# First attention steps among the last batch's items, first gate and fusion among the last turned tiles, parts moved in fewer transfers

**Profile.** How to read it: one execution, slowest core, us unless ns; L and a number is a source line. 1 busy time by engine, 2 the same in 40 slices (tenths; PEclk the granted TensorE clock), 3 DMA queues, 4 the chain that set the end, 5 groups by cost and what they waited for, 6 DMA issues and landing times. The chain is left out here.

```text
span 2176.3 us, 45841 instructions
## 1 busy us (share of the span) xinstructions
PE 1704.6 (78%) x11000; PEld 897.8 (41%) x11000; DVE 1730.8 (80%) x3270; ACT 1591.7 (73%) x3081; POOL 1003.6 (46%) x1965
## 2 busy tenths in 40 slices
PE   5788888873687787887877877877877878788985
PEld 4677777762122222222222222222222222466663
DVE  5345565633899999999999999999999999465640
ACT  2244444432699999999999999999999999433321
POOL 1233333321135556556555555555555555363442
PEclk7799999986699999999999999999999999767865
DMA  3667777674111111111111111111111110135453
GB/s 88 190 174 198 198 197 197 189 202 93 34 29 31 31 28 32 30 28 33 29 29 32 29 30 32 28 31 31 28 32 30 28 32 24 31 116 150 129 147 106
DMA packets 241096, 170.05 MB, mean 78 GB/s; under 512 B 50016, under 2 KB 226248, under 8 KB 241032
## 3 DMA queue, kind: packets, MB, share of 16 engines
q1 hardware_dynamic: 217480, 138.17, 23.0%
q10 hardware_dynamic: 16384, 18.89, 3.7%
q0 software_dynamic: 7168, 12.24, 2.0%
HBM read 117.95 MB, written 51.19 MB: 78 GB/s over the span
## 5 line engine op out<-in xcount | busy, mean ns | idle before, releaser
L1814 DVE TENSOR_REDUCE stat<-ps 128x1 f32<-128x746 f32 x768 | 704.7, 918 | 6.9 <-PE ps L945 6.9
L958 PE MATMUL ps<-parts 99*128 99x373 bf16 (+1 forms) x1536 | 388.1, 334 | 141.6 <-ACT x_t L1258 61.9
L945 PE MATMUL ps<-parts 96*128 96x373 bf16 (+1 forms) x1536 | 390.4, 337 | 136.2 <-ACT rest L1249 59.2
L1258 ACT ACTIVATE x_t<-ps 128x746 f32<-128x746 f32 x384 | 308.2, 803 | 6.3 <-PE ps L958 5.6
L978 PE MATMUL ps<-x_t,v_head 128*17 128x373 f32 (+1 forms) x1536 | 312.4, 485 | 0.0
L945 PEld LDWEIGHTS ps<-parts 96*128 96x128 bf16 (+1 forms) x1536 | 107.5, 110 | 470.3 <-ACT xin L1249 120.3
L958 PEld LDWEIGHTS ps<-parts 99*128 99x128 bf16 (+1 forms) x1536 | 107.3, 109 | 383.6 <-ACT x_t L1258 164.5
L1536 POOL CAST mp<-stat 128x6 bf16<-128x6 f32 x128 | 24.2, 189 | 484.0 <-DVE stat L1814 484.0
L1249 ACT ACTIVATE xin<-ps,stat 128x746 f32<-128x746 f32 x192 | 171.4, 893 | 10.9 <-DVE stat L1814 10.0
L1563 POOL TENSOR_TENSOR stat<-stat,plus_half 128x6 f32<-128x6 f32 x128 | 170.9, 1335 | 14.8 <-POOL mp L1546 6.9
L1820 DVE TENSOR_REDUCE stat<-xin 128x1 f32<-128x746 f32 x192 | 175.3, 913 | 0.0
(11 more groups left out here) (284 smaller groups left out, 3395.7 us busy)
## 6 DMA issues: line engine op xcount, KB each, us to landing
arena<-in_L_ffn_w SPq DMA_DIRECT2D x176, 256.0 KB, 3.7
parts<-parts_dram SPq DMA_DIRECT2D x896, 24.0 KB, 1.7
parts_dram<-parts ACTq DMA_DIRECT2D x256, 72.0 KB, 2.1
ys_dram<-v_all SPq DMA_DIRECT2D x40, 256.0 KB, 2.2
parts<-parts_dram SPq DMA_DIRECT2D x128, 72.0 KB, 1.8
max_dram<-mp_t SPq DMA_DIRECT2D x512, 1.1 KB
v_all<-xs_dram SPq DMA_DIRECT2D x8, 832.0 KB, 6.3
parts<-parts_dram SPq DMA_DIRECT2D x128, 48.0 KB, 1.7
```

The source lines that it names most:

```text
L945: last = nc.tensor.matmul(ps[0:m, 2 * (t % 2) + r, 0:W], q_st[slot][0:SK, c0:c0 + m], k_st[slot][0:SK, r * PITCH:r * PITCH + W], start=Tru ...
L958: last = nc.tensor.matmul(ps[0:m, 4 + r, 0:W], k_st[slot][0:STACK, c0:c0 + m], q_st[slot][0:STACK, r * PITCH:r * PITCH + W], start=True, s ...
L1258: nc.scalar.activation(e_ring[n_slot(slot, t)][:, :, 0:W], ps[:, 4:6, 0:W], ACT.Exp, scale=0.5).then_inc(s["t_exp"], 1)
L1814: nc.vector.tensor_reduce(stat[slot][:, 0, t:t + 1], ps[:, 2 * (t % 2):2 * (t % 2) + 2, 0:W], XY_AXES, ALU.max, negate=True).then_inc(s["n ...
```

**Starting point.**

| what | value |
| --- | --- |
| time, median of 3 | 2187.79 us (2181.93 to 2189.34) |
| the profiled execution's own time | 2178.13 us, span 2176.3 us |
| mean granted TensorE clock | 0.915 of full speed |
| busy over the span | PE 78%, DVE 80%, ACT 73%, POOL 46% |
| tile row maximum on DVE (L1814) | 768 instructions, 918 ns each, 6.9 us idle ahead of them |
| stores of parts (L1220) | 256 transfers of 72 KB on ACT's queue, 2.1 us to landing |
| loads of stacks (L694, L697) | 896 of 24 KB, 128 of 72 KB, 128 of 48 KB on SP's queue, 1.7 to 1.8 us |

**Computes.**

```python
h = relu(conv5(x))                                         # layer 0, token mixing
n = layernorm(h); h = h + mean(n Wv) + n (theta(n)^T n Wv) / (L sqrt(d))
h = h + top1_moe6(layernorm(h))                            # 6 experts, 128 -> 512 -> 128, capacity never reached
n = layernorm(h)                                           # layer 1, attention with 8 heads of 16
attn1 = softmax(q1 k1^T / 4); attn2 = softmax(q2 k2^T / 4) # per batch and head, 746 x 746
gate_in = window_stats(attn1), window_stats(attn2)         # mean, std, max, min of windows of 2 rows
alpha = sigmoid(mlp(gate_in))                              # 8 -> 32 -> 16 -> 1
h = h + ((alpha attn1 + (1 - alpha) attn2) v) Wo
h = h + top1_moe16(layernorm(h))                           # 16 experts, 128 -> 128, capacity int(1.2 N / 16)
```

**Modification.** BRIDGE places the last items of batches 6 and 7 among the first sixteen row tiles of the attention, on TensorE, ScalarE and VectorE; two runs of the batch stage go. The first five stacks go to other parts of SBUF (the places of the expert weights of layer 1 and of the expert rows of layer 0), so that they can be loaded while parts are still stored. The row of ones in the key stacks is set by transfers, not by VectorE. The parts are laid out in DRAM by channel and go out in one transfer per projection instead of eight; a stack comes in six transfers instead of nine. Bodies 0 and 1 of the attention are written out ahead of TensorE's loop. DRAIN places the gates of batches 0 and 1 and the fusion and output projection of batch 0 among the last twelve turned tiles, and the last window statistics go to a later run.

```diff
@@ -218,6 +219,21 @@
+BRIDGE = {
+    PE: {0: [("qk3", B - 2)], 2: [("v", B - 2)], 11: [("x3t", B - 1)], 12: [("qk0", B - 1), ("qk1", B - 1)],
+         13: [("qk2", B - 1), ("qk3", B - 1)], 14: [("v", B - 1)]},
+    ACTE: {0: [("qk3", B - 2)], 2: [("v", B - 2)], 10: [("x3t", B - 1)], 11: [("qk0", B - 1)],
+           12: [("qk1", B - 1), ("qk2", B - 1)], 13: [("qk3", B - 1)], 14: [("v", B - 1)]},
+    DVE: {1: [("qk3", B - 2)], 7: [("mix", B - 1), ("x3s", B - 1)], 8: [("x3n", B - 1)], 12: [("qk0", B - 1)],
+          13: [("qk1", B - 1)], 14: [("qk2", B - 1)], 15: [("qk3", B - 1)]},
+}
+EARLY = 5
...
@@ -282,10 +298,21 @@
     return [(kind, x, b) for _, kind, x, b in sorted(out, key=lambda item: item[0])]
+DRAIN = {
+    PE: {1: [("gates", "feat", 0)], 2: [("gates", "g1", 0)], 4: [("gates", "g2", 0)], 5: [("gates", "g3", 0)],
+         7: [("gates", "feat", 1)], 8: [("fuse", "fuse", 0)], 9: [("gates", "g1", 1)], 10: [("fuse", "wo", 0)],
+         11: [("gates", "g2", 1)], 12: [("gates", "g3", 1)]},
+    ACTE: {0: [("gates", "feat", 0)], 1: [("gates", "g1", 0)], 3: [("gates", "g2", 0)], 4: [("gates", "g3", 0)],
+           6: [("gates", "feat", 1)], 7: [("fuse", "fuse", 0)], 8: [("gates", "g1", 1)], 10: [("gates", "g2", 1)],
+           11: [("gates", "g3", 1)]},
+}
 def third_part(engine, run):
...
@@ -302,7 +329,7 @@
             return ctx.enter_context(nc.semaphore(name))
-        parts_dram = nc.dram_tensor("parts_dram", (B * H, 4, PARTS, HD, N_ALL), BF16).ap()
...
@@ -423,7 +450,8 @@
         x3_t = sb("x3_t", [P, N_ALL])
         parts = sb("parts", [P, 4, PARTS, N_ALL], BF16)
         rest = sb("rest", [P, N_ALL])
-        full = [rest[:, :], h_acc[:, :, :].rearrange("p t c -> p (t c)")]
+        split_rest = sb("split_rest", [P, N_ALL])
+        full = [split_rest[:, :], h_acc[:, :, :].rearrange("p t c -> p (t c)")]
         h_all = sb("h_all", [P, B, NT * C])
...
@@ -502,6 +530,22 @@
         stacks = parts[0:STACK, :, :, :].rearrange("p n a c -> p (n a) c")
         q_st = [stacks[:, i, :] for i in range(SLOTS)]
         k_st = [stacks[:, SLOTS + i, :] for i in range(SLOTS)]
+        def early(at, n):
+            a = arena[0:STACK, at:at + n * N_ALL].bitcast(BF16).rearrange("p (k c) -> p k c", c=N_ALL)
+            return [a[:, i, :] for i in range(2 * n)], a[SHIFT0:STACK, 0:n, :]
+        AT_XS = W_RING * 2 * HID + H_RING * HID
+        AT_NAT = AT_XS + 3 * NJ * C + NT * C
+        (first_st, first_ones), (next_st, next_ones) = early(AT_NAT, SLOTS - 1), early(AT_XS, EARLY - SLOTS + 1)
+        k_early, q_early = first_st[0:3] + next_st[0:2], first_st[3:6] + next_st[2:4]
+        later_ones = stacks[SHIFT0:STACK, SLOTS:2 * SLOTS, :]
+        def q_of(g, slot):
+            return q_early[g * SLOTS + slot] if isinstance(g, int) and g * SLOTS + slot < EARLY else q_st[slot]
+        def k_of(g, slot):
+            return k_early[g * SLOTS + slot] if isinstance(g, int) and g * SLOTS + slot < EARLY else k_st[slot]
...
-        def qk_pair(n, alone):
-            return n if alone else 3
+        def qk_pair(n, b):
...
@@ -593,8 +633,6 @@
                 run(i, plan(engine, True, True, True, True))
             run(B - 1, plan(engine, True, True, True, True, False))
             run(B, plan(engine, False, True, True, True))
-            run(B + 1, plan(engine, False, False, True, True))
-            run(B + 2, plan(engine, False, False, False, True))
...
@@ -654,9 +692,48 @@
                     sp.dma_start(dst.rearrange("(n p) c -> p n c", p=P),
                                  hid2[:, 0:C].unsqueeze(1).to_broadcast((P, NJ1, C))).then_inc(s["xs1_zeroed"], 16)
+            def set_ones(dst, n):
+                k = dst.shape[1] * N_ALL // P
+                sp.dma_start(dst, ones_bf[0:PARTS, :].unsqueeze(1).to_broadcast((PARTS, k, P))).then_inc(s["ones_set"], 16)
+                sp.wait_ge(s["ones_set"], 16 * n)
+            def load_stacks(bh, m, q_to, k_to, slot, j):
+                if not (isinstance(j, int) and j < EARLY + SLOTS):
+                    need(sp, s["t_scored"], NT * (j - SLOTS + 1))
+                elif j >= SLOTS:
+                    sp.wait_ge(stack_loaded[slot], 16 * LOADS * (j // SLOTS))
+                q, k = (parts_dram[bass.ds(bh // H, 1), 2 * m + i, bass.ds(bh % H * HD, HD), :, :].rearrange("o d a c -> (o d) a c")
+                        for i in range(2))
+                row = 0
+                for p in range(PARTS):
+                    n = (PARTS - p) * HD
+                    sp.dma_start(q_to[row:row + n, :], q[:, 0:PARTS - p, :].rearrange("d a c -> a d c")).then_inc(stack_loaded[slot], 16)
+                    sp.dma_start(k_to[row:row + n, :], k[:, p:p + 1, :].rearrange("d a c -> a d c").to_broadcast((PARTS - p, HD, N_ALL))
+                                 ).then_inc(stack_loaded[slot], 16)
+                    row += n
+            def load_first(j):
+                load_stacks(j // 2, j % 2, q_of(j // SLOTS, j % SLOTS), k_of(j // SLOTS, j % SLOTS), j % SLOTS, j)
+            def store_parts(b, n):
+                sp.wait_ge(s["qk_split"], 4 * b + n + 1)
+                sp.dma_start(parts_dram[b, n], parts[:, n, :, :]).then_inc(parts_stored[n], 16)
             def run(i, items):
                 if isinstance(i, int) and i == 1:
                     prepare_experts()
+                if isinstance(i, int) and i == B - 1:
+                    sp.wait_ge(s["wb_stored"], 48)
+                    for n in range(4):
+                        sp.wait_ge(parts_stored[n], 16)
+                    set_ones(first_ones, 1)
+                    for j in range(SLOTS - 1):
+                        load_first(j)
                 for kind, item in items:
                     if kind == "front" and item == "conv":
                         if not (isinstance(i, int) and i + 1 >= B):
@@ -678,51 +755,47 @@
             for dst, src in weight_loads:
                 sp.dma_start(dst, src).then_inc(s["w_loaded"], 16)
             first_part(SP, run, sp.Fori)
-            for n in range(4):
-                sp.wait_ge(parts_stored[n], 16 * H * B)
-            sp.wait_ge(s["wb_stored"], 48)
-            sp.wait_ge(s["xs1_zeroed"], 32)
-            def load_stacks(bh, m, slot, j):
-                need(sp, s["t_scored"], NT * (j - SLOTS + 1))
-                q, k = parts_dram[bh, 2 * m], parts_dram[bh, 2 * m + 1]
-                row = 0
-                for p in range(PARTS):
-                    n = (PARTS - p) * HD
-                    sp.dma_start(q_st[slot][row:row + n, :],
-                                 q[0:PARTS - p].rearrange("a d c -> (a d) c")).then_inc(stack_loaded[slot], 16)
-                    for a in range(PARTS - p):
-                        sp.dma_start(k_st[slot][row + a * HD:row + (a + 1) * HD, :],
-                                     k[p]).then_inc(stack_loaded[slot], 16)
-                    row += n
-            def load_shift(slot, j):
+            def load_shift(slot, j, q_to):
                 need(sp, s["max_turned"], j + 1)
                 for q in range(4):
                     sp.dma_start(max_dram[slot].rearrange("a t w -> (a t) w")[:, 32 * q:32 * q + 32],
                                  mp_t[slot][32 * q:32 * q + PARTS * NT, :]).then_inc(s["max_stored"], 16)
                 sp.wait_ge(s["max_stored"], 64 * (j + 1))
-                sp.dma_start(q_st[slot][SHIFT0:STACK, :],
+                sp.dma_start(q_to[SHIFT0:STACK, :],
                              max_dram[slot].rearrange("a t w -> a (t w)")).then_inc(shift_loaded[slot], 16)
             def steps(g, last):
                 for slot in range(SLOTS):
                     j = g * SLOTS + slot
-                    load_shift(slot, j)
+                    load_shift(slot, j, q_of(g, slot))
                     nxt = slot + SLOTS - 1
                     if nxt >= SLOTS and last:
                         continue
-                    load_stacks(g * 2 + nxt // 2, nxt % 2, nxt % SLOTS, j + SLOTS - 1)
-            for j in range(SLOTS - 1):
-                load_stacks(j // 2, j % 2, j, j)
-            steps(0, False)
-            with sp.Fori(1, BODIES - 1) as g:
+                    load_stacks(g * 2 + nxt // 2, nxt % 2, q_st[nxt % SLOTS], k_st[nxt % SLOTS], nxt % SLOTS, j + SLOTS - 1)
+            sp.wait_ge(s["up_ps"], NJ * B)
+            store_parts(B - 2, 2)
+            set_ones(next_ones, 2)
+            load_first(3)
+            store_parts(B - 2, 3)
+            load_first(4)
+            load_shift(0, 0, q_of(0, 0))
+            for n in range(4):
+                store_parts(B - 1, n)
+            load_shift(1, 1, q_of(0, 1))
+            for n in range(4):
+                sp.wait_ge(parts_stored[n], 16 * B)
+            set_ones(later_ones, 3)
+            load_first(5)
+            load_first(6)
+            load_shift(2, 2, q_of(0, 2))
+            load_shift(3, 3, q_of(0, 3))
+            steps(1, False)
+            with sp.Fori(2, BODIES - 1) as g:
                 steps(g, False)
```

(129 more changed lines are left out.)

**Outcome.** The kernel now needs 1.5% less time.

The changed kernel takes 2154.48 us, median of four runs (2144.06 to 2159.02), against 2185.17 us of the kernel before (2181.93 to 2189.34). The ratio is 0.985, with a 95% interval from 0.9821 to 0.9878. The profiled executions have spans of 2152.1 and 2176.3 us.

A forecast was written before the change was run, and what follows sets the result against it. The prediction took VectorE to bound the attention, one tile every 1.68 us, and latency to bound the boundary before it. Its terms, 28 + 10 + 8 - 1 = 45 us off 2187.8, gave 2143 us, between 2122 and 2163.

The forecast's parts named there:

- 28 at the boundary between batch stage and attention: Boundary of batch stage and attention: sixteen row tiles among the last items save 34 us at best, 28 us after waits.
- Tiles moved into idle time of VectorE are worth their whole length: Boundary: VectorE takes one tile every 1.68 us, so each tile moved forward into its idle time saves that whole time.
- The early stack loads may give back 1 or 2 us: Batch stage: three early stack loads on the sync queue may cost 1 or 2 us; 1 is taken off the sum.
- Fewer stores are worth 8 us in the batch stage: Batch stage: one store issue in place of eight frees ScalarE's 4.10 us, about 1.3 us a batch, 8 us in all.
- The end of the attention is worth 10 us: End of attention: the first fusion and most of its 16.6 us run amid the turned tiles, saving 10 us.
- Six us off for waits between items and tiles: Boundary: 6 us taken off the 34 for waits on the gather, the norm and the chain of four projections.

**Why the forecast was right, and which steps of it missed.**

The forecast was 2143 us, between 2122 and 2163, from a sum of 45 us: 28 at the boundary between batch stage and attention, 10 at the end of the attention, 8 from fewer stores in the batch stage, less 1 for the early stack loads. The kernel takes 2154.48 us, 30.7 less than before: inside the range, with the main mechanism as forecast, but with a third of the sum missing. The missing part is at the boundary. The terms ahead of the end of the row tiles were 28 + 8 - 1 = 35 us, and the row tiles ended 20.4 us earlier (1833.15 against 1853.52).

**The main cause of the gain is that row tiles run among the last items of batches 6 and 7.** The attention is bound by VectorE, and at the boundary VectorE was idle more than half of the time (busy 23.92 of the 60 us from 490 on), behind a chain of gather, norm and four projections. With all items put back ahead of the first row tile, and all else as changed, the kernel took 2170.28 us, 15.8 us more, and the row tiles ended 15.0 us later. The second part is the first fusion among the last turned tiles: with the third stage as before the kernel took 2166.81 us, 12.3 more, of which 9.4 us are the way from the last row statistics to the first fusion. The third part is fewer transfers, alone worth 7.6 us on the kernel before (2179.65 us, median of ten runs, against 2187.26, median of 17).

**Tiles moved into idle time of VectorE are worth their whole length: right for VectorE, too high for the kernel.** In the 60 us from 490 on VectorE is busy 49.26 us where it was 23.92. The sixteen tiles with their items took from 504.45 to about 551.5 us, 47 us, where 45 were forecast from 498 on. They started late, for the reason that comes next. So the sixteenth tile ended some 25.5 us earlier than the 577 of before, where 28 were forecast. But not all of that is the tiles: they are 27 us long, and with all items put back ahead of them the row tiles ended only 15.0 us later. The tiles also hold up the items between which they stand (the last instruction of the last split of batch 7 starts at 548.88 among the tiles and at 541.98 with the items ahead), and a part of the 25.5 us is the shorter chain of projections with fewer stores, for which the forecast counted another 8.

**The early stack loads may give back 1 or 2 us: wrong, this is the step that failed.** They made the stretch between the fetches of expert rows of batches 6 and 7 9.9 us longer (60.5 us, 50.6 before). The forecast left out that the sync engine also issues all expert weights. Setting the ones, waiting for them to land and 18 issues held it for 16 us (412.2 to 428.0), and TensorE stood without weights for 11.04 us. Two runs show that the place in the queue is the cause. With the ones and these loads behind the last weights that wait was gone and the stretch took 49.3 us, but the last expert outputs now stood behind the stacks and landed later, VectorE waited 9.50 us for their gather, and the kernel took 2153.43 us. With the loads in two gaps in which neither weights nor outputs were due, the wait for the gather was 2.51 us, the row tiles ended 5.6 us earlier and the kernel took 2146.49 us, 8.0 less than as changed. The Trainium skill, "DMA: Bandwidth & Descriptors", section "Issuing engines are not separate DMA queues", says that issuing from several engines saves only the sequencer's time to initiate a transfer, usually small relative to the transfer itself. Here that time, with one wait for the ones to land, is what the expert weights stood behind for 16 us, small or not beside the transfers. The same skill, "Perfetto Trace Analysis", section "Per-engine timelines", has the sequencer that issues such a transfer wait until its semaphores are satisfied and its descriptors are generated before it is free for the next instruction; the trace agrees, with no weight issued between 411.9 and 429.1 us.

**Fewer stores are worth 8 us in the batch stage: right size, wrong place.** ScalarE stood still 4.10 us at the one group of eight stores that the forecast took for all four of a batch, and in the batch from 343 to 398 us it stood still 3.4 us at two of the four. But it had slack there: on the kernel before, with the fewer transfers alone, that stage took 326.4 us from batch 1 to batch 7 against 323.1. The gain came at the boundary, where the projections of the last batch are one chain: the first row maximum came 3.6 us earlier (546.01 against 549.61) although the last batch had arrived 5.5 us later. That the total of 7.6 us is close to the 8 forecast is luck.

**The end of the attention is worth 10 us: right.** The first fusion follows the last row statistics after 9.9 us in place of 19.3, so it is 9.4 us, and the third stage keeps it. The second fusion did not close up: it follows 16.2 us behind the first, 16.6 before.

**Six us off for waits between items and tiles: about right in size, but they fell elsewhere.** VectorE waited only 0.72 us for the gather. The larger wait came later, and from the same queue: the sync engine issued the twelve loads of the sixth and seventh stack (556.28 to 563.84) ahead of the transfers that bring the third step's row maxima, turned at 561.28, into its stack. TensorE waited 3.21 us for these:

```profile
569.58 0.81 PE L1030 MATMUL ps<-arena 99*128 99x373 bf16 x2 [3.21 <-DMA arena<-max_dram]
```

Its granted clock fell from 0.99 to 0.50, as the stretches 560 to 569.5, 569.5 to 576 and 576 to 583 us show:

```profile
560.00:569.50 9.50, 5.52 (x38) 2.09 (x38) 9.01 (x12) 7.61 (x16) 2.50 (x7) 0.99 0.17 53
569.50:576.00 6.50, 6.08 (x26) 1.58 (x26) 3.40 (x5) 4.54 (x9) 0.27 (x1) 0.50 0.00 0
576.00:583.00 7.00, 7.00 (x32) 3.42 (x28) 4.31 (x6) 4.34 (x10) 1.74 (x6) 0.50 0.01 1
```

At that level, 1.2 GHz, TensorE could not keep up with VectorE: two steps took 13.85 and 13.14 us (turns at 561.28, 575.13 and 588.27) in place of 10.16, so 6.7 us more, the wait for the transfers included. The kernel before lost 2.9 us at one step (turns at 575.27 and 588.31), without such a wait, while its clock was still low (0.50 from 560 to 576, 0.57 from 576 to 588 us). The net loss is 3.8 us. The Trainium skill, "TensorE: Matmul & The Clock Gate", Part 1, says that the throttled state is the default and that activity releases it, which agrees with the clock of 1.00 from 583 us on, after TensorE had been busy 13.08 of 13.5 us at 0.50.

How the gain adds up can be read from the end of the row tiles in one trace each. It came at 1853.52 in the kernel before, at 1847.64 with only the fewer transfers (5.9 us earlier), at 1848.10 with the whole change but all items ahead of the tiles (0.5 later), and at 1833.15 in the changed kernel (15.0 earlier). With the 9.4 us at the end of the attention that makes 29.8 us, against 30.7 between the medians. The step of 0.5 us hides two large ones. In the kernel with the items ahead of the tiles, the fetch of batch 7 came 7.6 us later than with only the fewer transfers (461.43 against 453.79), as the stretch from the fetch of batch 6 on took 60.5 us in place of 49.9, but from there to the first row maximum it took 81.4 us in place of 92.2. There the stacks are loaded early, VectorE sets no ones and the first tiles don't wait for the last store; which of these brings how much was not measured.

Of the 14.6 us that the boundary is short of its 35, the early loads explain between 6.6 us (the 5.6 that came back at the end of the row tiles with the loads in two gaps, and the 1 that had been counted for them) and 10.9 (the whole 9.9, and the 1). The two slow steps explain 3.8. A split of the rest is not shown.

**What to carry to other kernels.**

Where one stage is bound by one engine and the stage ahead of it ends in a chain of small dependent steps, put the bound engine's first tiles between those steps, and take off their worth what they hold up in the chain. Before a transfer is moved earlier, look at what is issued behind it on the same engine: the cost of a move is its issue time and its waits, charged to the next thing in the queue, and it need not show as a busy compute engine. Taking issue time off an engine pays in a chain and not where that engine has slack, so look for the row behind the issue and ask who waits for it.

**What the runs showed of the hardware.**

- Fewer loads of a stack saved hardly any issue time. In the kernel before with only the fewer transfers, six took the sync queue 4.1 us for the first stack and 3.9 for the second (537.05 to 541.14 to 545.00); in the kernel before, nine took 4.1 us (543.26 to 547.38). In the second stack the loads of 72 KB take 0.72 and 0.76 us each, those of 24 KB 0.42. The store behaved otherwise: one of 576 KB was issued in 0.34 us, eight of 72 KB took 3.65 to 4.73 us.
- A single wait of 3.21 us on TensorE was followed by about 13 us at half of its clock (0.50 from 569.5 to 583 us), in which VectorE, the bound engine, lost another 3 us.
- The time of one and the same kernel varies by 1.1% (2174.81 to 2199.51 us in 17 runs of the kernel before), so that a difference of 8 us between medians of four runs needs a marker in the traces beside it, here the last turn of the row statistics.
